# A decoder layer on one core: longer rows of small products, earlier sums, one residual buffer for each batch parity, and another spread of the feed forward

### What is the reference?

```python
x = x + self_attention(layernorm(x))        # q = k = v = x Wv^T + bv; then Wo, bo
x = x + cross_attention(ctx, layernorm(x))  # keys, values from ctx; bias on keys, masked by length
x = x + ffn(layernorm(x))                   # silu(x Wg^T) * (x Wu^T), then Wd^T; hidden 1536, int weights / 127
# attention: softmax(scores) @ values, over 512 keys
```

### What was edited?

Values: two key tiles are multiplied in one row. Denominators: in six of the eight groups of a batch the four tiles of exponentials are summed into a tile of their own (`acc`) ahead of one block of products with ones; the third tile is added by VectorE in self attention's groups 2 and 3 ("d") and by GpSimd in cross attention ("p"); groups 0 and 1 of self attention ("n") keep two blocks, which now stand together. The denominators of all groups but the last of self attention move to the slot of the next group's first values. The residual lives in one buffer that is updated in place, and two buffers alternate by batch. The feed forward is placed by a running weight of each slot instead of into every slot without certain steps; its input is kept for a whole batch. Some slots of other steps move.

```diff
-MID = 38
+MID = 40
-LEAD = {SA: 22, CA: 28}
+LEAD = {SA: 22, CA: 30}
-FIRST_FFN = 19
+FIRST_FFN = 27
+LEVEL = 285
+LEVEL_MID = 210
+ROOM = 400
+SUMS = {SA: "nndd", CA: "pppp"}
+WEIGHT = {"maxima": 50, "probs": 50, "values": 210, "denom": 210, "proj": 150, "out_proj": 150, "norm": 100,
+          "proj_t": 100, "back_d": 100, "back_o": 100, "shift": 25}
+GATE_UP, DOWN = 200, 300
...
                 for kt in range(T):
-                    put(at + HG * kt + HG - 1 + LAG, AFTER, ("values", b, x, g, kt))
+                    put(at + HG * (kt | 1) + HG - 1 + LAG, AFTER, ("values", b, x, g, kt))
                 put(at + 18, AFTER, ("evacuate", b, x, g))
-                put(at + 19, AFTER, ("denom", b, x, g, 0))
-                put(at + 22, AFTER, ("denom", b, x, g, 1))
-                put(at + 23, AFTER, ("den_copy", b, x, g))
+                put(at + 8, OTHER, ("sum_first", b, x, g, 0), ("sum_first", b, x, g, 2))
+                for j in range(0, HG, 1 if SUMS[x][g] == "d" else 2):
+                    if SUMS[x][g] != "n":
+                        put(at + THIRD + j, OTHER, ("sum_third", b, x, g, j))
+                put(at + (18 if SUMS[x][g] == "n" else 16), OTHER, ("sum_last", b, x, g, 0), ("sum_last", b, x, g, 2))
+                last = x == SA and g == G - 1
+                d = at + (DENOM_MID if last else UNITS + HG + HG - 1 + LAG)
+                put(d, AFTER, ("denom", b, x, g))
+                put(d + 1, AFTER, ("den_copy", b, x, g))
...
     for b in range(B):
-        slot = sa_slot(b + 1, FIRST_FFN)
-        for piece in ffn_pieces(b):
-            while any(s[0] in ("out_proj", "proj", "norm", "values") for kind in slots.get(slot, ()) for s in kind):
+        slot, room, counted = sa_slot(b + 1, FIRST_FFN), 0, 0
+        for weight, piece in ffn_pieces(b):
+            begins = claim_of(piece[0][1]) is not None
+            ends = any(release_of(step) is not None for _, step in piece)
+            while True:
+                room += LEVEL_MID if PHASE <= slot % PERIOD < PHASE + MID else LEVEL
+                room -= sum(WEIGHT.get(s[0], 0) for kind in slots.get(slot, ()) for s in kind)
+                room = max(-ROOM, min(ROOM, room))
+                if ((room >= weight // 2 or slot >= sa_slot(B, FIRST_FFN))
+                        and (not begins or max(held[slot], held[slot + 1]) < BANKS)):
+                    break
                 slot += 1
...
-        res1 = sb("res1", [P, T, D], F32)
-        res2 = sb("res2", [P, T, D], F32)
-        xn = sb("xn", [P, 4, D], F32)
+        res = [sb("res0", [P, T, D], F32), sb("res1", [P, T, D], F32)]
+        xn = sb("xn", [P, 2, D], F32)
+        acc = sb("acc", [P, HG, S], F32)
-        x3T = sb("x3T", [P, 2, KD, HALF], F16)
+        x3T = sb("x3T", [P, 2, KD, S], F16)
-        attn_raw = sb("attn_raw", [P, 2, S], F32)
+        attn_raw = sb("attn_raw", [P, S], F32)
...
                 elif kind == "load_x":
                     b = step[1]
-                    sp.wait_ge(div_used, USES * b)
-                    sp.dma_start(res1[:], x[b].rearrange("(t p) d -> p t d", p=P)).then_inc(x_in, 16)
+                    need(sp, stored, 16 * T * (b - 1))
+                    sp.dma_start(res[b % 2][:], x[b].rearrange("(t p) d -> p t d", p=P)).then_inc(x_in, 16)
...
                 elif kind == "denom":
-                    _, b, x_, g, half = step
-                    key = step[:4]
-                    if half == 0:
-                        claim(key)
-                    pe.wait_ge(sums, 4 * use(b, x_, g) + 2 + 2 * half)
-                    slot = 1 + 2 * half
-                    for i in range(HG):
-                        summed = probs[:, slot, i, :] if x_ == CA else probs[:, slot, :, P * i:P * (i + 1)]
-                        last = nc.tensor.matmul(bank_of(key)[DH * i:DH * (i + 1), :], ones[:], summed,
-                                                start=half == 0, stop=half == 1)
+                    _, b, x_, g = step
+                    claim(step)
+                    pe.wait_ge(sums, 4 * use(b, x_, g) + 4)
+                    tiles = (acc, probs[:, 3]) if SUMS[x_][g] == "n" else (acc,)
+                    for n, tile in enumerate(tiles):
+                        for i in range(HG):
+                            summed = tile[:, i, :] if x_ == CA else tile[:, :, P * i:P * (i + 1)]
+                            last = nc.tensor.matmul(bank_of(step)[DH * i:DH * (i + 1), :], ones[:], summed,
+                                                    start=n == 0, stop=n == len(tiles) - 1)
                     last.then_inc(denom_done, 1)
...
                 elif kind == "probs":
-                    if kt % 2 == 0 and j % 2 == 0:
-                        need(act, sums, 4 * (u - 1) + kt + j // 2 + 1)
-                    elif kt % 2 and j == 0:
-                        need(act, denom_done, 2 * (u - 1) + 1 + kt // 2)
+                    if j == 0:
+                        need(act, values_done, T * (u - 1) + kt + 1)
+                    if kt == 0 and j % 2 == 0:
+                        need(act, sums, 4 * (u - 1) + j // 2 + 1)
+                    elif u and kt >= 2:
+                        how = SUMS[(u - 1) // G % 2][(u - 1) % G]
+                        if kt == 3 and how == "n":
+                            act.wait_ge(denom_done, u)
+                        elif kt == 2 and how == "d":
+                            act.wait_ge(third_added, thirds(u - 1) + j + 1)
+                        elif kt == 2 and how == "p" and j % 2 == 0:
+                            act.wait_ge(third_added, thirds(u - 1) + j // 2 + 1)
+                        elif j % 2 == 0:
+                            act.wait_ge(sums, 4 * (u - 1) + 3 + j // 2)
...
+                elif kind == "sum_third" and SUMS[step[2]][step[3]] == "d":
+                    _, b, x_, g, j = step
+                    u = use(b, x_, g)
+                    dve.wait_ge(exp_done, UNITS * u + 2 * HG + j + 1)
+                    dve.wait_ge(sums, 4 * u + j // 2 + 1)
+                    nc.vector.tensor_tensor(acc[:, j], acc[:, j], probs[:, 2, j], ALU.add).then_inc(third_added, 1)
...
-                elif kind == "values" and step[4] % 2:
-                    _, b, x_, g, kt = step
-                    pool.wait_ge(values_done, T * use(b, x_, g) + kt + 1)
-                    for j in (0, 2):
-                        nc.gpsimd.tensor_tensor(probs[:, kt, j:j + 2], probs[:, kt - 1, j:j + 2],
-                                                probs[:, kt, j:j + 2], ALU.add).then_inc(sums, 1)
+                elif kind == "sum_first":
+                    _, b, x_, g, j = step
+                    u = use(b, x_, g)
+                    if j == 0:
+                        need(pool, denom_done, u)
+                    pool.wait_ge(exp_done, UNITS * u + HG + j + 2)
+                    nc.gpsimd.tensor_tensor(acc[:, j:j + 2], probs[:, 0, j:j + 2], probs[:, 1, j:j + 2],
+                                            ALU.add).then_inc(sums, 1)
+                elif kind == "sum_last":
...
+                    if how == "n":
+                        nc.gpsimd.tensor_tensor(probs[:, 3, j:j + 2], probs[:, 2, j:j + 2], probs[:, 3, j:j + 2],
+                                                ALU.add).then_inc(sums, 1)
+                    else:
+                        nc.gpsimd.tensor_tensor(acc[:, j:j + 2], acc[:, j:j + 2], probs[:, 3, j:j + 2],
+                                                ALU.add).then_inc(sums, 1)
+                elif kind == "sum_third" and SUMS[step[2]][step[3]] == "p":
+                    _, b, x_, g, j = step
+                    u = use(b, x_, g)
+                    pool.wait_ge(exp_done, UNITS * u + 2 * HG + j + 2)
+                    pool.wait_ge(sums, 4 * u + j // 2 + 1)
+                    nc.gpsimd.tensor_tensor(acc[:, j:j + 2], acc[:, j:j + 2], probs[:, 2, j:j + 2],
+                                            ALU.add).then_inc(third_added, 1)
```

More of the change, by code:

```diff
@@ L1 @@
+from collections import Counter
 from contextlib import ExitStack
@@ L40 @@
 PHASE = G * UNITS
-MID = 38
+MID = 40
 PERIOD = 2 * PHASE + MID
-LEAD = {SA: 22, CA: 28}
+LEAD = {SA: 22, CA: 30}
 Q_LAST_TILE = (1, 2, 3)
 LAG = 2
-LATE = 4
-OUT_AT = 33
-PROJ_AT = 14
-FIRST_FFN = 19
+LATE = 3
+OUT_AT = 35
+OUT_AT_MID = 33
+THIRD = 13
+DENOM_MID = 22
+FOLD = 7
+PROJ_AT = 11
+FIRST_FFN = 27
+LOAD_X = 22
+ADD_BO = (26, 28, 30, 36)
+LN1_AT = 40
+LN1_STATS = (0, 1, 2, 3)
+LN1_RSTD = 9
+LN1_SCALE = (12, 14, 16, 18)
+LN3_AT = 15
+LN3_SCALE = 4
+LN3_STEP = 1
+LEVEL = 285
+LEVEL_MID = 210
+ROOM = 400
+NORM2 = 6
+FOLD_MID = 8
+LN2_STATS, LN2_SCALE = 1, 4
+SUMS = {SA: "nndd", CA: "pppp"}
 def max_sequence(x):
@@ L105, in ffn_pieces @@
         for m in range(MH):
[L106 to L112, removed]
+            out.append((GATE_UP, [(0, ("gate_up", b, hf, m, 0))]))
+            out.append((GATE_UP, [(0, ("gate_up", b, hf, m, 1)), (1, ("silu", b, hf, m)), (2, ("hidden", b, hf, m))]))
         for t in (2 * hf, 2 * hf + 1):
```

(100 more changed lines are left out.)

55 lines of the change are left out of this document (32 added, 23 removed).

### What does the profiler show before the change?

The page is one execution under the profiler, slowest core; times in us unless marked ns, Lnnn a source line. Parts: engine busy times, 40 slices in busy tenths (PEclk is TensorE's granted clock), DMA queues, the critical chain, the costliest instruction groups (busy, mean ns, idle before and its releaser), DMA issues.

```text
span 1970.3 us, 34665 instructions
## 1 busy us (share of the span) xinstructions
PE 1748.3 (89%) x13632; PEld 873.5 (44%) x13632; DVE 1237.5 (63%) x2155; ACT 906.1 (46%) x1807; POOL 948.8 (48%) x730
## 2 busy tenths in 40 slices
PE   3886989899898998999999998989989999899979
PEld 2231335453454435553355533555345542555246
DVE  3656667575667657585674757667575756747433
ACT  1462555335552455524653355524555245542632
POOL 1252366524664256633665246643467326662542
PEclk9686999999999999999999999999999999999989
DMA  4732061102401034110511124110341104211000
GB/s 132 155 119 87 9 135 28 45 27 41 114 24 45 20 53 111 35 32 11 114 55 41 27 38 116 29 45 20 49 106 29 42 17 76 66 35 28 12 1 22
DMA packets 109396, 107.86 MB, mean 55 GB/s; under 512 B 38297, under 2 KB 87833, under 8 KB 108209
## 3 DMA queue, kind: packets, MB, share of 16 engines
q1 hardware_dynamic: 107186, 105.37, 22.3%
q10 hardware_dynamic: 2048, 0.27, 0.1%
HBM read 46.58 MB, written 8.41 MB: 28 GB/s over the span
## 4 chain that ended last, share of the span: by engine, by line
PE 58%; DVE 21%; POOL 10%; ACT 4%; issue 4%; DMA 2%; SPq 1%; DVEq 0%; POOLq 0%; ACTq 0%
PE score_a L627 9%; PE work L738 9%; DVE negmax L952 8%; POOL probs L1046 8%; PE score_b L643 7%; PE work L721 6%; PE attn L655 6%; PE attn L661 5%; PE work L704 5%; PE work L676 5%; PE work L600 5%; DVE den L958 4%; DVE hraw L998 2%; DVE th L994 2%; PE work L588 1%
## 5 line engine op out<-in xcount | busy, mean ns | idle before, releaser
L952 DVE TENSOR_REDUCE negmax<-score_a 128x1 f32<-128x512 f32 x1024 | 682.3, 685 | 381.1 <-PE score_a L627 375.2
L1046 POOL TENSOR_TENSOR probs<-probs 128x1024 f32<-128x1024 f32 x256 | 598.2, 2357 | 548.1 <-PE attn L655 360.5
L803 ACT ACTIVATE probs<-score_b 128x512 f32<-128x512 f32 x1024 | 594.9, 598 | 511.7 <-PE score_b L643 504.3
L627 PE MATMUL score_a<-k_stack,q_stack 99*128 99x512 f16 (+1 forms) x1024 | 409.1, 401 | 97.8 <-DVE negmax L952 77.8
L643 PE MATMUL score_b<-q_stack,k_stack 100*128 100x512 f16 (+1 forms) x1024 | 397.0, 390 | 20.6 <-ACT probs L803 18.2
L627 PEld LDWEIGHTS score_a<-k_stack,q_stack 99*128 99x128 f16 (+1 forms) x1024 | 100.4, 98 | 328.1 <-DVE negmax L952 234.8
L1072 POOL TENSOR_TENSOR hid<-hraw,hid 128x256 f16<-128x256 f32 x192 | 134.6, 701 | 225.9 <-ACT hid L848 225.8
L738 PE MATMUL work<-wd,hid 128*128 128x512 f16 x768 | 188.7, 391 | 22.0 <-DVE hraw L998 22.0
L721 PE MATMUL work<-x3T,wg 128*128 128x256 f16 x1536 | 200.9, 274 | 5.6 <-DVE x3T L928 5.6
L721 PE MATMUL work<-x3T,wu 128*128 128x256 f16 x1536 | 200.3, 273 | 0.0
L721 PEld LDWEIGHTS work<-x3T,wg 128*128 128x128 f16 x1536 | 149.2, 98 | 56.7 <-issue 18.0
(11 more groups left out here) (75 smaller groups left out, 1417.4 us busy)
## 6 DMA issues: line engine op xcount, KB each, us to landing
k_stack<-pqT SPq DMA_DIRECT2D x192, 128.0 KB
q_stack<-pqT SPq DMA_DIRECT2D x96, 128.0 KB
xin<-in_x SPq DMA_DIRECT2D x32, 256.0 KB, 7.7
res<-in_x SPq DMA_DIRECT2D x8, 1024.0 KB, 5.4
v_ctx<-in_ctx SPq DMA_DIRECT2D x8, 1024.0 KB, 6.1
keyT<-in_ctx_kT SPq DMA_DIRECT2D x32, 256.0 KB, 3.4
out<-res SPq DMA_DIRECT2D x32, 256.0 KB, 2.0
q_stack<-actT SPq DMA_DIRECT2D x96, 64.0 KB
```

What stands on the lines that cost most here:

```text
L627: nc.tensor.matmul(score_a[:, n % 2, :], q_stack[0:K_MAX[x_], g, j, P * t:P * (t + 1)], k_stack[0:K_MAX[x_], g, j, :], start=True, stop=Tr ...
L803: nc.scalar.activation(probs[:, kt, j, :], score_b[:, n % 2, :], ACT.Exp, scale=(1.0 / (SP_ * SP_ * DH ** 0.5), 1.0 / CA_SCORE)[x_]).then_ ...
L952: nc.vector.tensor_reduce(negmax[:, g % 2, T * j + t:T * j + t + 1], score_a[:, n % 2, :], AX_X, ALU.max, negate=True).then_inc(max_done, 1)
L1046: nc.gpsimd.tensor_tensor(probs[:, kt, j:j + 2], probs[:, kt - 1, j:j + 2], probs[:, kt, j:j + 2], ALU.add).then_inc(sums, 1)
```

### What were the times without the change?

| | before |
|---|---|
| median of 3 runs | 1972.48 us (1971.0 to 1972.49) |
| the profiled execution | 1972.14 us |
| its span | 1970.3 us |
| TensorE matmul busy | 1748.3 us (89%) |
| VectorE busy | 1237.5 us (63%) |
| ScalarE busy | 906.1 us (46%) |
| GpSimd busy | 948.8 us (48%) |
| mean granted TensorE clock | 0.96 |

### What did the forecast say?

The prediction took TensorE to set the pace in the steady periods, busy 216.73 of 236 us, so work taken off it shortens the kernel. Gains of 51 + 30 + 25, about 105 us, gave 1870 us, range 1815 to 1935.

### Faster or slower?

Faster: a run takes 1.6% less time than it did.

| | before | after |
|---|---|---|
| median, 4 runs each | 1972.49 us (1971.0 to 1974.89) | 1940.49 us (1937.6 to 1942.27) |
| ratio | | 0.9835, 95% interval 0.9818 to 0.9852 |
| span of the profiled execution | 1970.3 us | 1935.8 us |
| TensorE busy / idle in the span | 1748.3 / 222.0 us | 1693.8 / 242.0 us |
| VectorE, GpSimd busy | 1237.5, 948.8 us | 1335.9, 1107.5 us |

The kernel became 32 us faster; 105 were forecast, and the time lies above the range. In the span of the profiled execution TensorE is busy 54.5 us less and idle 20 us more.

The account below looks back on a forecast made before the run.

Parts of the forecast that it names:

- same: Whole kernel: the outcome of neither faster nor slower, chance 0.03, beside faster 0.87 and slower 0.10.
- the added sums: 64 more GpSimd sums at 2357 ns, 151 us on 949 busy, taken as off TensorE, both engines keeping a third of their time.
- VectorE's added work: 64 adds on VectorE, priced by the 685 ns of a maximum at about 44 us, counted as off TensorE.
- The granted clock: TensorE's clock in the steady periods, read as 0.99; no term was given for a change in it.
- The products with ones: Denominators on TensorE: six groups of eight need one block instead of two, 48 blocks less at 1.06 us, about 51 us.
- The long rows: Values in two double blocks per group, most denominators behind them: fewer changes to and from score products, 46 us, counted as 30.
- The spread of the feed forward and the shared residual buffers: TensorE's idle time: a few us less in each of seven periods, and one wait freed; counted as 25 us.
- The rival: Cross attention: GpSimd's sums become the exponentials' last release, 151 us land on the path, about 2015 us; slower had chance 0.10.

### Why was the prediction wrong?

The direction was right; of 105 us forecast 32 came, 1.65%, less than the 2% that separates faster from same, a case that was given a chance of 0.03. The main cause: GpSimd's sums stand in the way of the rest far more than before. With the sums cut to a sixteenth of their columns the kernel before took 1933.63 us, 40 less, and the changed kernel 1850.64, 90 less. So the change with the sums cut is worth 83 us, and the whole sums take back 50 of them. The other 22 us of the forecast are missing with cut sums too.

- **GpSimd and VectorE keep a third of their time, so the added sums were put at nothing.** This step failed. Both engines did keep it (VectorE was 69% busy, GpSimd 57%), but idle time of an engine says nothing of what its instructions hold up. The changed kernel runs VectorE's scale of the layer norms' rows beside sums on GpSimd, at the head of a batch (the feed forward's layer norm) and between the two attentions. The scale went from 693 to 1373 ns in the mean, and TensorE's wait for it from 6.2 to 46.2 us; with the sums cut, from 1373 to 689 ns and from 46.2 to 16.4 us. In the profiled spans the cut saved 48 us more in the changed kernel than in the one before, 29 of them busy time of TensorE and 19 idle time; the idle time at the scaled rows alone makes 31, and the other idle time is 12 less. The 64 added sums alone are not the cause: with them undone, and with them the single blocks that they buy, the kernel took 1936.8 us, the scale still 1348 ns and TensorE's wait for it 36.1 us. By the traces it is what runs beside the sums; no run moved only that.
- **VectorE's added work: 44 us forecast, off the path.** The 64 adds took 55.0 us, and VectorE's busy time rose by 98.4, as the held scale brought 44.2 more.
- **The granted clock was left out.** It was read as 0.99 and kept. An estimate from the mean clock, with its two levels, is 2 × (1 − 0.944) × 1935.8 = 217 us at the lower level where 158 had passed (0.96 of 1970.3), and with the sums cut 111 (0.97 of 1849.5). The same 13,248 products kept TensorE busy 1693.8 us, and 1652.0 with the sums cut: of the 86 us between these two profiled spans 42 are busy time and 44 idle.
- **The products with ones: 51 us forecast.** They fell from 136.3 to 98.1 us, 38, since each block that is left takes 1.23 us (80 blocks) where it took 1.06; with the sums cut it takes 1.10. And the end saw none of it: with the two blocks back in all groups, and the added sums gone, these products took 54.8 us more, but TensorE worked only 28 us more in all and idled 25 less, and the kernel took 1936.8 us. The engines that made the single blocks possible cost TensorE what they saved.
- **The long rows: 30 us forecast.** The mechanism was right: with the values back in short blocks TensorE's products with them took 20 us more, 0.16 us for each of 128 changes, where the lines gave 0.26 and the forecast used 0.17. That kernel took 2000.37 us, 60 more, but the same edit moved most of the feed forward to later slots, and 39 of the 60 us are idle time. What the rows alone are worth stays open.
- **The spread of the feed forward and the shared residual buffers: 25 us of idle time forecast to go.** It went in the cross attention (in one batch from 4.7 to 1.9 us), but the self attention lost more, in its second group from 1.3 to 5.3: over a batch, which took 231.4 us where the forecast took 236, idle time went from 18.8 to 21.1 us, and in the whole program it rose by 20.
- **The rival, the sums as the last release of the exponentials in the cross attention.** That did not happen: one cross attention took 84.7 us with whole sums and with cut ones. The price lay outside it. (Its sum, 1972 − 105 + 151, is 2018 us and not 2015.)

### What carries over to other kernels?

When work is moved to an engine with time to spare, list what the other engines do beside it, not only its busy share: here a sum on GpSimd could hold a VectorE operation that reads SBUF, the maxima queued behind it came later, and TensorE stood behind those. A saving on the fullest engine counts only in stretches where that engine sets the pace; read busy and idle time by stretch, and cut the suspected work in both kernels, before and after, to price what a change exposes. TensorE's idle time can be paid twice: here the rows of products behind two idle stretches ran at the lower clock. And where a layout weighs its slots, an edit to one step moves others: count what moved before a run is read as the price of that step.

### What did the runs show of the hardware?

- Beside GpSimd's sums the one-input scale on VectorE slipped in after the sum that ran (0.54 us alone, 2.11 beside), while the two-input operation waited for the whole row of sums: cut into short ones, it took 4.26 us, of which 3.7 passed until the last of 12 in a row had ended.
- VectorE's maxima, which read PSUM, did not feel GpSimd: one took 685 ns before and 681 after, with 158.7 us more of GpSimd's time in the program, and five took 3.24 us beside the short sums.
- A row of 64 products with values took 1.93 us at the full clock and 3.65 at the lower one, behind idle stretches of 2.44 and 2.21 us. With the sums cut it took 1.98 us behind an idle stretch of 2.21.
